# Gathering the rows of the experts with three bf16 products instead of one in float32

## The edit

The rows of `xn` are no longer scaled by VectorE. GpSimd scales them and splits each value into three bf16 parts, `x_part[0]` to `x_part[2]`: the value rounded, the rest rounded, and the rest of that. `placed` is kept in bf16, where 0 and 1 are exact. `gather` multiplies the three parts one behind the other into the same columns of a float32 bank. So one product in float32 becomes three in bf16, and the sum stays float32. The count of `placed_w_done` is one higher everywhere, since the end of the split takes its first step.

```diff
--- before.py
+++ after.py
@@ -176,7 +176,8 @@
 
         moe_hT_even = [ra[:, 2432 + 512 * i:2944 + 512 * i].rearrange("p (c t) -> p c t", c=4) for i in range(2)]
         moe_hT_odd = [ra[:, 3456 + 256 * i:3712 + 256 * i].rearrange("p (c t) -> p c t", c=2) for i in range(2)]
-        placed = ra[:, 3968:3968 + PLACED].rearrange("p (e s) -> p e s", s=CAP)
+        placed = ra[:, 3968:3968 + PLACED // 2].bitcast(BF16).rearrange("p (e s) -> p e s", s=CAP)
+        x_part = [ra[:, 4864 + 256 * k:5120 + 256 * k].bitcast(BF16) for k in range(3)]
         moe_xq = [ra[:, 11264 + 1024 * i:12288 + 1024 * i].rearrange("p (c n) -> p c n", c=C) for i in range(2)]
         placed_w = [rd[:, 18432 + 256 * i:18688 + 256 * i].rearrange("p (e s) -> p e s", s=CAP) for i in range(2)]
         moe_y = [xnT[:, :, :].rearrange("p c t -> p (c t)"), ra[:, 1920:2432]]
@@ -419,6 +420,14 @@
             rstd_of(1)
             attention_values(0)
             rstd_of(2)
+            pool.wait_ge(rstd_ready, 5)
+            pool.wait_ge(xn_ready, 5)
+            pool.wait_ge(xT_ps, 5)
+            link(pool.tensor_scalar(xn[:, :], xn[:, :], rstd, None, ALU.mult))
+            link(pool.tensor_copy(x_part[0], xn[:, :]))
+            link(pool.tensor_tensor(xn[:, :], xn[:, :], x_part[0], ALU.subtract))
+            link(pool.tensor_copy(x_part[1], xn[:, :]))
+            pool.tensor_tensor(x_part[2], xn[:, :], x_part[1], ALU.subtract).then_inc(placed_w_done, 1)
             pool.wait_ge(places_done, 2)
             for q in range(PAIRS // 2 - 1):
                 if q >= 2:
@@ -863,7 +872,6 @@
                                   r_place[:, 2 * DENSE + e0:2 * DENSE + e1].unsqueeze(2).broadcast_to([P, n, CAP]),
                                   ALU.is_equal).then_inc(places_done, 1)
 
-            dve.tensor_scalar(xn[:, :], xn[:, :], rstd, None, ALU.mult)
             place(0, 4)
             link(dve.scalar_tensor_tensor(r_em, ps[:, 1, 0:E0], float(CAP), r_em, ALU.is_lt, ALU.mult))
             link(dve.tensor_scalar(coef, r_em, r_rec, 0.5, ALU.mult, ALU.mult))
@@ -1375,12 +1383,14 @@
             def gather(q, half):
 
                 pe.wait_ge(places_done, min(q, 1) + 1)
+                pe.wait_ge(placed_w_done, 1)
                 if q:
                     pe.wait_ge(xq_sb, 2 * (q - 1) + half + 1)
-                src = xn[:, :].rearrange("p (c q) -> p c q", c=C)
-                for c in range(2):
-                    ins = pe.matmul(ps[:, half, c * 256:(c + 1) * 256], src[:, 2 * half + c, :],
-                                    placed[:, 4 * q:4 * q + 4, :].rearrange("p e s -> p (e s)"), start=True, stop=True)
+                for c in range(2 * half, 2 * half + 2):
+                    for k in range(3):
+                        ins = pe.matmul(ps[:, half, c % 2 * 256:(c % 2 + 1) * 256], x_part[k][:, c * P:(c + 1) * P],
+                                        placed[:, 4 * q:4 * q + 4, :].rearrange("p e s -> p (e s)"),
+                                        start=(k == 0), stop=(k == 2))
                 ins.then_inc(xq_ps, 1)
 
             def gate_up_queued(p, j, turn):
@@ -1406,7 +1416,7 @@
                 if odd:
                     ins = pe.transpose(ps[:, 6, P:2 * P], h[:, 2 * P:3 * P], ident)
                 else:
-                    pe.wait_ge(placed_w_done, q + 1)
+                    pe.wait_ge(placed_w_done, q + 2)
                     for c in range(2):
                         ins = pe.transpose(ps[:, 6, (1 + c) * P:(2 + c) * P],
                                            placed_w[q % 2][:, 2 * c:2 * c + 2, :].rearrange("p e s -> p (e s)"), ident)
```

## The program it belongs to

```python
flat_e = sel.reshape(-1)
order = jnp.argsort(flat_e)
slot = jnp.where(pos < C, se * C + pos, E * C)
xg = x_pad[t_slot].reshape(E, C, H)               # the gather
g = jnp.einsum('ech,ehi->eci', xg, w_gate)
u = jnp.einsum('ech,ehi->eci', xg, w_up)
y = jnp.einsum('eci,eih->ech', jax.nn.silu(g) * u, w_down).reshape(E * C, H)
out = jnp.zeros((T + 1, H), x.dtype).at[t_slot].add(w_slot[:, None] * y)
```

## Baseline

| | |
|---|---|
| median of 3 runs | 367.62 us (366.87 to 367.95) |
| the profiled execution | 367.68 us |
| its span, first to last instruction | 365.8 us |
| TensorE matmuls busy | 355.6 us, 97% |
| VectorE, ScalarE, GpSimd busy | 145.2, 91.2, 35.7 us |
| gather on TensorE, busy | 14.8 us in 56 recorded matmuls |
| DMA | 79.41 MB, mean 217 GB/s |

### Profiler output for the unedited kernel

One profiled execution on the slowest core, in us unless ns is written; L12 is line 12 of the kernel. 1 busy time (PEld: TensorE's weight loads), 2 busy tenths in 40 slices (PEclk: granted clock), 3 DMA queues, 4 the chain that ended last, 5 costly groups with the idle time before them and its releaser, 6 DMA issues.

```text
span 365.8 us, 5114 instructions
## 1 busy us (share of the span) xinstructions
PE 355.6 (97%) x2079; PEld 217.4 (59%) x2079; DVE 145.2 (40%) x319; ACT 91.2 (25%) x181; POOL 35.7 (10%) x72
## 2 busy tenths in 40 slices
PE   7898999999999999999999999999999999999997
PEld 6797677777778565756544443344356545554455
DVE  2128555777552126436103212311356344563131
ACT  1011344556442002311312221221113025130110
POOL 1005000000000010011000000000028310011210
PEclk9999999999999999999999999999999999999999
DMA  7999999900002500025489898899969920000000
GB/s 255 426 419 443 421 422 429 404 20 2 0 2 67 222 0 2 2 63 225 168 349 438 343 418 351 341 406 381 442 243 423 426 101 0 2 0 0 0 0 30
DMA packets 7799, 79.41 MB, mean 217 GB/s; under 512 B 992, under 2 KB 1760, under 8 KB 2912
## 3 DMA queue, kind: packets, MB, share of 16 engines
q1 hardware_dynamic: 7776, 79.09, 52.8%
HBM read 78.82 MB, written 0.26 MB: 216 GB/s over the span
## 4 chain that ended last, share of the span: by engine, by line
PE 88%; DVE 5%; DMA 3%; issue 1%; ACT 1%; SPq 1%; ACTq 0%
PE ps L1395 10%; PE ps L1568 9%; PE ps L1132 8%; PE ps L1155 7%; PE ps L1422 4%; PE ps L1224 4%; PE ps L1499 4%; PE ps L1144 4%; PE ps L1382 4%; PE ps L1441 3%; DMA ra<-in_wq 3%; PE ps L1355 3%; PE ps L1082 2%; PE ps L1337 2%; PE ps L1433 2%; PE ps L1275 2%
## 5 line engine op out<-in xcount | busy, mean ns | idle before, releaser
L1395 PE MATMUL ps<-rd,ra 128*64 128x384 f32 x224 | 38.9, 489 | 0.0
L1155 PEld LDWEIGHTS ps<-rd,ra 128*128 128x128 f32 x256 | 29.9, 192 | 4.4 <-issue 4.1
L1155 PE MATMUL ps<-rd,ra 128*128 128x128 f32 x256 | 31.3, 275 | 0.0
L1132 PE MATMUL ps<-rd 128*128 128x512 f32 x64 | 30.2, 594 | 0.0
L1395 PEld LDWEIGHTS ps<-rd,ra 128*64 128x64 f32 x224 | 15.5, 137 | 24.3 <-issue 24.3
L892 DVE SCALAR_TENSOR_TENSOR ra<-ra,ps 128x192 f32<-128x192 f32 x14 | 5.0, 354 | 61.3 <-ACT ra L567 61.3
L1568 PE MATMUL ps<-rd,xnT 128*128 128x512 f32 x64 | 28.0, 593 | 0.0
L476 ACT ACTIVATE ra<-ps,sv 128x1024 f32<-128x1024 f32 x16 | 17.8, 1114 | 35.1 <-DVE sv L718 35.1
L1033 PE MATMUL ps<-ones 128*128 128x256 bf16 x177 | 24.9, 286 | 1.0 <-POOL ones L397 1.0
L718 DVE TENSOR_REDUCE sv<-ps 128x1 f32<-128x1024 f32 x16 | 19.6, 1222 | 12.5 <-PE ps L1132 12.5
L1033 PEld LDWEIGHTS ps<-ones 128*128 128x128 bf16 x177 | 17.6, 102 | 7.0 <-issue 3.4
(11 more groups left out here) (260 smaller groups left out, 504.7 us busy)
## 6 DMA issues: line engine op xcount, KB each, us to landing
rd<-in_ring SPq DMA_DIRECT2D x7, 2560.0 KB, 8.7
rd<-in_ring SPq DMA_DIRECT2D x7, 2048.0 KB, 9.6
rd<-in_f1gu SPq DMA_DIRECT2D x8, 1024.0 KB, 13.1
rb<-in_wb SPq DMA_DIRECT2D x1, 5120.0 KB, 34.6
ra<-in_e SPq DMA_DIRECT2D x2, 2560.0 KB, 16.6
rb<-in_b SPq DMA_DIRECT2D x1, 5120.0 KB, 21.2
ra<-in_wr SPq DMA_DIRECT2D x4, 1152.0 KB, 16.3
rd<-in_ring SPq DMA_DIRECT2D x2, 2304.0 KB, 14.6
```

The source lines that it names most:

```text
L1132: ins = pe.matmul(ps[:, 2 * (u % 2) + half, :], rows, kvT[:, u % 2, half * 512:half * 512 + 512], start=True, stop=True)
L1155: ins = pe.matmul(ps[:, 6, 0:P], probT_x[u % 2][:, j, :], kvr[:, u % 2, j, :], start=(j == 0), stop=(j == J - 1))
L1395: ins = pe.matmul(ps[CAP * e:CAP * e + CAP, 2 + p % 2, 0:2 * I0].rearrange("p (g n) -> p g n", g=2), moe_xq[q % 2][:, c, CAP * e4:CAP * e4 ...
```

## Expected

TensorE, busy 97% of the span, was taken to bound the kernel. Products saving 3.17 us and VectorE 0.17 us made 3.34 us off, from a median of 367.62 to 364.4 us, range 363.8 to 366.3 us.

## Measured

Faster: a run takes 0.96% less time than it did.

The changed kernel takes 363.86 us in the median of 4 runs (363.42 to 364.34), the kernel before 367.26 us in the same comparison (4 runs, 366.87 to 367.95). The ratio is 0.9904, with an interval of 0.9882 to 0.9927: faster by 1.0%, 3.4 us. The profiled execution took 364.09 us with a span of 362.3 us.

The account below looks back on a forecast made before the run.

Parts of the forecast that it names:

- the first gather: Expert stage on TensorE, two halves: 1.73 us less twelve products of 0.11 us, 0.41 us saved.
- gather(1, 0): Gather half at 181.04: nothing saved, since TensorE would stand 0.20 us earlier and wait for ScalarE's copy.
- gather(1, 1): Next gather half: 0.87 to 0.66 us, 0.21 us saved, with the following load still later than ScalarE's copy.
- the even halves: Five gather halves that follow transposes: 0.21 us saved each, 1.05 us, within 0.37 us of room behind ScalarE's copy.
- the odd ones: Five gather halves that follow a down product: 1.06 to 0.76 us, 0.30 us saved each, 1.50 us.
- the VectorE term: Row scaling leaves VectorE's queue, 0.40 us; TensorE's first transposes of hidden rows wait less, 0.17 us saved.
- how the numbers follow: Range and chances: a faster product pace gives 0.25 us, earlier runs spread 0.3%; forecast as it stands 0.64.
- The first transposes: Sign on TensorE in the expert stage: transposes of hidden rows should start some 0.2 us earlier.
- Rival (a): Weight loads show between the gather's bf16 products: 366.0 or 366.5 us in part (0.13), 372.3 us in full (0.03).
- Rival (b): GpSimd's split ends too late for the first gather, deciding from 12.0 us in all: 373.8 us; chance 0.06.
- Rival (c): GpSimd's split and VectorE's big compare disturb each other, stretching the compare by 0.64 us: 364.8 us; chance 0.06.
- Rival (d): ScalarE's copies set the loads behind all even halves and one other, 1.26 us given back: 365.7 us; chance 0.05.

Follow-up runs that it names:

- scale_only: Against the changed kernel: only the scaling stays on GpSimd, one-hot matrix and gather float32 again; 366.71 us, ratio 0.9998 to the kernel before.
- four_products: Against the changed kernel: four bf16 products per chunk instead of three, the third part multiplied twice; 366.87 us, ratio 0.9986 to the kernel before.
- two_parts: Against the changed kernel: two bf16 parts and products instead of three, the rest of the rows dropped; 361.97 us, ratio 0.9856 to the kernel before.
- after_again: The changed kernel once more without an edit, timed against the kernel before in more rounds; 363.89 us, ratio 0.9915.
- split_late_16: Against the changed kernel: sixteen more GpSimd casts of the rows ahead of the split; 372.84 us, ratio 1.0151 to the kernel before.
- split_late_8: Against the changed kernel: eight more GpSimd casts of the rows ahead of the split; 364.65 us, ratio 0.992 to the kernel before.
- vector_scales: Against the changed kernel: VectorE scales the rows as before and GpSimd only splits, starting after it; 364.74 us, ratio 0.9931 to the kernel before.

## Review

### Why the prediction was right, and where it was not

**The sum held, term by term.** By the chain: the first gather 1.73 - 1.31 = 0.42 us (0.41 worked out); gather(1, 0) nothing, its 0.2 us reappearing as a wait of 0.20 us for ScalarE ahead of line 1379; gather(1, 1) 0.21; the even halves 0.21 each; the odd ones 0.30 each; VectorE 0.17. Together some 3.35 us, beside 3.34 worked out and 3.37 measured between the marks. Six products at 0.11 us, read from warm-up matmuls that compute nothing, priced 84 products that do, and the period of 12.33 us came out to the digit. scale_only shows the VectorE term alone, four_products and two_parts the price of a product.

**The step that failed is the time that the saving was taken from**, in the parts on the sum and on how the numbers follow, and with it the range's lower end. The ratio of 0.9904 on the 367.26 us of the same comparison is 363.73 us: 0.67 us under the forecast of 364.4, and below the range's start at 363.8. The median of 363.86 lies just inside, but 2 of the 4 runs of after (363.42 and 363.63) and 3 of the 6 of after_again lie below it too. The 0.67 us have three parts:

- 0.12 us are a slip in the sum. The median before lay 0.06 us under the profiled execution, so that 367.62 - 3.34 = 364.28 us was the forecast that followed; the 0.06 us were added to 364.34 in place of being taken off. With the same 0.6 us below it the range would have started at 363.7.
- 0.36 us are the median itself. The 367.62 us were the median of three runs; a fourth, of 366.91 us, made it 367.26, and the two later comparisons had 366.75 and 367.6.
- 0.19 us are what the ratio's saving, 3.53 us, has above the 3.34 of the sum. The interval of the ratio holds 2.7 to 4.3 us, and in after_again the saving by the ratio is 3.12 us, so this part cannot be told from scatter.

For all of this I had carried 0.25 us for a faster product pace and let "the runs before spread 0.3% in all" stand for the rest. The runs showed no faster pace beyond the 0.01 us of a piece, but a start that scatters by 1.3 us between executions. The profiled execution of before, at 367.68 us, lay late: its start mark of 39.80 is the third latest of the ten. The saving of 3.34 us should have been taken off the whole spread of the runs shown, 366.87 to 367.95 us, which gives 363.5 to 364.6 us before any doubt on the terms.

**One sign of the list was put wrongly.** The first transposes were to start 0.2 us earlier. From the mark they start 12.61 us later, as before (12.62); it is the piece that is shorter, since the wait lay inside it, and the gather behind it that starts 0.18 us earlier.

**Rival (a), loads that show, is out.** The line of the gather in the changed kernel, weight loads and matmuls (ns least/median/most, then first and last start, shape):

```profile
L1391 PEld LDWEIGHTS ps<-ra x84: 96/98/100, 172.9 to 248.9; 128*128 128x128 bf16 x84
L1391 PE MATMUL ps<-ra x84: 272/273/284, 173.1 to 249.0; 128*128 128x256 bf16 x84
```

84 loads of different weights, 98 ns each, and a product every 0.11 us (1.31 us for 12). The load fits under the product before it. By the rule of the Trainium skill (TensorE: Matmul & The Clock Gate, Back-to-back issue gap), with its figures for 128 columns, I had estimated 25 ns more for each; no piece of this trace shows them at 256 columns, and the measurement decides. The odd halves are 0.10 us longer in five places, as the prediction counted it for an open load behind 64-wide weights. One argument against this rival was weaker than it looked: the float32 matmuls of line 1155 are no shorter streams. By four_products each recorded float32 matmul takes as long as two bf16 ones, and 128 columns of it (0.112 us) as long as 256 in bf16 (0.109).

**Rival (b), a late split,** did not come about: the five took 5.46 us, below the lower bound of 5.8. The scalar product alone was slower than the row I had (1.58 beside 1.15 us), and the casts were about half of it (0.61). What it would cost was priced too low: split_late_16 waited 6.21 us longer and lost 8.55, since the rival left out what the granted clock takes after a wait of that length. The point from which it was to decide, 12.0 us, was not tested closely: in split_late_8 GpSimd took 12.5 us from its first product to the end of the split, 1.6 us of it the cast that waited, and 0.99 us were lost.

**Rival (c), engines in each other's way,** is there, and of another form than the one I priced. The split is over by 166.77, so in after only the product of line 863 pays, at a place where it costs nothing: VectorE waits 2.84 us for TensorE behind it. In vector_scales and split_late_8, where GpSimd is still at work from 169 on, the large compare keeps its 1.76 us. Of the loss, 1.2 and 1.0 us, the larger part comes through a small VectorE instruction that is held for the whole of a two-input product, 0.90 us in both. The Trainium skill (GPSIMD Engine Reference, Key points) says that the two share their memory interfaces; the trace agrees, and shows that it can be either side that waits.

**Rival (d), ScalarE's copies,** did not bind at three products beyond gather(1, 0): the room of 0.27 and 0.37 us in the earlier trace rows shrank to 0.05 and 0.17 us, and TensorE's pieces behind kept their length. With two products it is gone.

### What to carry to other kernels

If a float32 product only moves rows by a 0-or-1 matrix, three bf16 products can stand in for it at three quarters of TensorE's time, provided another engine has cover for the split. That nothing is lost is the arithmetic of three parts of 8 bits; no run here measures it. The price of the new product can be read from any matmul of that type and shape in the trace, warm-up ones included. Work given to GpSimd should end before VectorE's urgent stretch begins, not just before its reader: by GpSimd's own time eight more casts would still have ended ahead of the gather's load, but beside VectorE each engine held the other, and 1 us was lost. Where a range is a fraction of a per cent wide, the scatter of the executions is its first term; the traced execution is one draw from it, and a median of three runs moves with the next run.

### What the runs showed of the hardware

- A float32 product of 128x128 by 128x256 took as long as four bf16 ones: 0.87 us for an even half in before (two of the former) and in four_products (eight of the latter).
- GpSimd and VectorE took turns in these rows rather than slowing each other down evenly: a VectorE product over 4 columns 0.29 to 1.19 us beside GpSimd's two-input product, GpSimd's cast 0.61 to 2.22 us beside the large compare, the compare itself 1.76 us with and without.
- On GpSimd a product with a scalar per partition over 128x512 took 1.58 us, more than one of two stored operands (1.15 to 1.21 us), and a cast to bf16 0.61 us.
- VectorE's compare took 1.76 us over 1536 columns with a bf16 result in after as with a float32 one in scale_only.
- In split_late_16, after 5.76 us without work, TensorE's granted clock stood at 0.50 through the gather and at 0.65 in the mean of 180 to 185 us; the two steps there took 2.34 us longer.
- The first 40 us of the program scattered by 1.3 us over the ten executions. In seven of them the chain goes back to the landing of a load of `in_wq`, from 29.59 (four_products) to 30.80 us (vector_scales), and in six of the seven the start mark follows it by 9.05 to 9.07 us; before, scale_only and split_late_8 have another path there. In the one pair of like kernels, after and after_again, the 320 us behind the mark repeated to 0.02 us.
